# Cosine attention: query, key and value projections as plain fp32 matmuls instead of three rounded products

**Trace summary.** How to read it: one execution, slowest core, us unless ns; L and a number is a source line. 1 busy time by engine, 2 the same in 40 slices (tenths; PEclk the granted TensorE clock), 3 DMA queues, 4 the chain that set the end, 5 groups by cost and what they waited for, 6 DMA issues and landing times.

```text
span 1242.3 us, 27452 instructions
## 1 busy us (share of the span) xinstructions
PE 1076.6 (87%) x9673; PEld 805.1 (65%) x9696; DVE 746.1 (60%) x1771; ACT 420.5 (34%) x887; POOL 449.2 (36%) x863
## 2 busy tenths in 40 slices
PE   3588888888789999997599999899998999987974
PEld 2245555545578888886467777677776777765653
DVE  3568888872395444443346666556666666663676
ACT  1156666655432233322432222222222222210431
POOL 3167777665354334432422222212222222100344
PEclk7789999997699999999799999999999999997998
DMA  4655444423301111113100000000000000000011
GB/s 113 156 123 124 90 88 88 85 43 92 85 1 46 51 52 50 56 53 79 43 16 10 5 8 8 10 11 10 10 10 11 10 10 9 2 1 1 1 29 39
DMA packets 56413, 53.74 MB, mean 43 GB/s; under 512 B 8089, under 2 KB 47257, under 8 KB 56289
## 3 DMA queue, kind: packets, MB, share of 16 engines
q1 hardware_dynamic: 45780, 38.50, 13.3%
q0 software_dynamic: 4320, 8.86, 2.6%
q10 hardware_dynamic: 6192, 4.74, 1.3%
HBM read 36.50 MB, written 15.56 MB: 42 GB/s over the span
## 4 chain that ended last, share of the span: by engine, by line
PE 67%; DVE 16%; issue 6%; DMA 4%; POOL 3%; ACT 2%; SPq 1%; DVEq 0%; POOLq 0%; ACTq 0%
PE bank L1006 8%; PE bank L1029 7%; PE bank L984 6%; PE bank L925 5%; PE bank L1058 5%; PE bank L902 4%; PE bank L991 4%; PE bank L1034 4%; DVE nm L1183 3%; PE bank L700 3%; PE bank L912 3%; PE bank L1049 2%; DMA maxscr<-nmt 2%; DVE arenaB L1510 2%; PE bank L680 2%
## 5 line engine op out<-in xcount | busy, mean ns | idle before, releaser
L1486 DVE TENSOR_TENSOR ET<-bank,dtab 128x512 f32<-128x512 f32 x192 | 129.7, 684 | 115.5 <-PE bank L1006 115.2
L1183 DVE TENSOR_REDUCE nm<-bank 128x2 f32<-128x512 f32 (+1 forms) x192 | 123.2, 683 | 50.7 <-PE bank L661 50.0
L1669 ACT ACTIVATE ET<-bank 128x512 f32<-128x512 f32 x192 | 110.3, 597 | 99.2 <-PE bank L680 97.6
L1006 PE MATMUL bank<-arenaA 64*128 64x128 f32 (+1 forms) x1024 | 111.7, 347 | 22.1 <-DVE ET L1486 22.1
L984 PE MATMUL bank<-xt,wqkv 128*128 128x256 f32 x768 | 121.1, 299 | 10.5 <-POOL xt L2035 4.2
L1800 ACT ACTIVATE arenaB<-bank 128x512 f32<-128x512 f32 x64 | 38.3, 599 | 252.3 <-PE bank L1034 244.9
L984 PEld LDWEIGHTS bank<-xt,wqkv 128*128 128x128 f32 x768 | 99.6, 193 | 34.7 <-issue 22.2
L1006 PEld LDWEIGHTS bank<-arenaA 64*128 64x128 f32 x1024 | 76.4, 189 | 46.2 <-DVE ET L1486 17.2
L1974 POOL DMA_INDIRECT spare<-x,idx x71 | 67.2, 946 | 107.2 <-PE bank L890 101.2
L1029 PE MATMUL bank<-ET,arenaC 128*64 128x256 f32 (+1 forms) x1024 | 99.8, 338 | 0.0
L1811 ACT ACTIVATE arenaA<-bank,bq 128x256 f32<-128x256 f32 x128 | 61.0, 476 | 113.4 <-PE bank L984 113.4
(11 more groups left out here) (210 smaller groups left out, 2277.2 us busy)
## 6 DMA issues: line engine op xcount, KB each, us to landing
scr<-arenaC SPq DMA_DIRECT2D x16, 384.0 KB, 3.0
arenaA<-scr SPq DMA_DIRECT2D x32, 192.0 KB
y<-spare SPq DMA_DIRECT2D x71, 64.0 KB
arenaA<-scr SPq DMA_DIRECT2D x32, 128.0 KB
w<-in_w ACTq DMA_DIRECT2D x16, 256.0 KB, 4.8
arenaC<-in_xT SPq DMA_DIRECT2D x16, 128.0 KB, 2.7
arenaA<-scr SPq DMA_DIRECT2D x32, 64.0 KB
x<-X SPq DMA_DIRECT2D x4, 512.0 KB, 5.4
```

The lines of the kernel that those rows point to most:

```text
L1006: last = nc.tensor.matmul(bank[2 + odd][:, n * n_q:(n + 1) * n_q], QK[rows, b.rem % 2, 1, pair, k0:k0 + P], QK[rows, b.rem % 2, 0, pair, k ...
L1183: nc.vector.tensor_reduce(out, bank[2 + i % 2][:, :].rearrange("p (h k) -> p h k", k=keys), axis=AX.X, op=ALU.max, negate=True).then_inc(m ...
L1486: nc.vector.tensor_tensor(ET3[:, j, :].rearrange("p (h q) -> p h q", h=shape[1]), bank[2 + j % 2][:, :].rearrange("p (h q) -> p h q", h=sh ...
L1669: nc.scalar.activation(ET[:, 3 * g + u, :], bank[i % 2][:, :], ACT.Exp, scale=DK0 ** -0.5).then_inc(exp_done, 1)
```

**Old kernel.**

| | before |
|---|---|
| median of 3 runs | 1246.48 us (1244.92 to 1248.43) |
| profiled execution, its own time | 1244.02 us |
| its span | 1242.3 us |
| mean granted TensorE clock | 0.943 |
| TensorE matmul busy | 1076.6 us (87%) |
| TensorE weight loads busy (overlap) | 805.1 us (65%) |
| VectorE busy | 746.1 us (60%) |
| ScalarE busy | 420.5 us (34%) |
| GpSimd busy | 449.2 us (36%) |
| the chain that ended last | TensorE 67%, VectorE 16%, issue 6%, DMA 4% |
| query/key projection, L984: 768 matmuls | 121.1 us busy, 602 to 1090 us |
| value projection, L991: 192 matmuls | 61.3 us busy, 611 to 1102 us |

**Computes.**

```python
Q = (x @ Wq + bq).reshape(Bsz, Tlen, H, dh)      # Wq, Wk, Wv: 128 x 1024
K = (x @ Wk + bk).reshape(Bsz, Tlen, H, dh)
V = (x @ Wv + bv).reshape(Bsz, Tlen, H, dh)
Qp = jax.nn.relu(Q)
Kp = jax.nn.relu(K)
...
    num = jnp.einsum('bhi,bhij->bhj', qc, S_cos) + jnp.einsum('bhi,bhij->bhj', qs, S_sin)
    den = jnp.sum(qc * z_cos + qs * z_sin, axis=-1)
...
return out @ Wo + bo
```

**Modification.** Each unit's outputs are formed by one plain fp32 matmul on the weights as loaded and the tokens as copied: two matmuls for a query/key unit (six before), one for a value unit (three before). The split weights, their rounding on ScalarE and subtraction on VectorE, and GpSimd's two passes over the tokens of each sequence (with their small spacing operations) are gone. ScalarE now copies the transposed tokens from PSUM into one of two token buffers, once TensorE is done with the sequence that used it, and TensorE waits for that copy.

```diff
--- before.py
+++ after.py
@@ -312,12 +312,8 @@
         arenaA3 = sb("arenaA3", [P, 8192])
         ET3 = sb("ET3", [P, UNITS, 512])
 
-        wide = H1 * DH1
-        wqkv0 = sb("wqkv0", [P, 3, wide], F32R)
-
-        wqkv = [wqkv0, sb("wqkv1", [P, 3, wide], F32R)]
         spread_r = sb("spread_r", [P, 8, P], F32R)
-        xt3 = sb("xt3", [P, 2, 2, S], F32R)
+        xt3 = sb("xt3", [P, 2, S])
         recs = sb("recs", [P, 2, S], F32R)
 
         piece2 = carve(arena2)
@@ -450,13 +446,10 @@
         y_out = [sem(f"y_out{i}") for i in range(3)]
         yg_in = [sem(f"yg_in{i}") for i in range(2)]
 
-        xt3_done = sem("xt3_done")
         w_coarse = sem("w_coarse")
         w1_split = sem("w1_split")
         w1_fined = sem("w1_fined")
         xp_done = sem("xp_done")
-        w_fine = sem("w_fine")
-        wv_fine = sem("wv_fine")
         ones_step = sem("ones_step")
         p3_ready = sem("p3_ready")
         relu_done = sem("relu_done")
@@ -968,7 +961,7 @@
             def project3(b, j):
 
                 if j == 0:
-                    pe.wait_ge(xt3_done, b.count(2, 2))
+                    pe.wait_ge(c_copied, b.count(1, 1))
 
                 if j < 10:
                     wait(pe, relu_done, b.count(16, 2 * (j - 1)) if j >= 2 else 0)
@@ -977,19 +970,15 @@
                 if j >= 10:
                     pe.wait_ge(v3_done, b.count(4, j - 9))
                 ps = bank[j % 2]
-                x = xt3[:, b.rem % 2]
+                x = xt3[:, b.rem % 2, :]
                 if j < 8:
-                    for k in range(2):
-                        for n, (v, u) in enumerate(PRODUCTS):
-                            last = nc.tensor.matmul(ps[:, k * S:(k + 1) * S], wqkv[v][:, k, j * P:(j + 1) * P],
-                                                    x[:, u, :], start=(n == 0), stop=(n == 2))
+                    for k, w in enumerate((wq, wk)):
+                        last = nc.tensor.matmul(ps[:, k * S:(k + 1) * S], w[:, j * P:(j + 1) * P], x,
+                                                start=True, stop=True)
                 else:
-                    if b.fixed() and b.index() == 0 and j == 8:
-                        pe.wait_ge(wv_fine, 1)
                     i, half = divmod(j - 8, 2)
-                    for n, (v, u) in enumerate(PRODUCTS):
-                        last = nc.tensor.matmul(ps[:, :], x[:, u, i * P:(i + 1) * P],
-                                                wqkv[v][:, 2, half * 512:(half + 1) * 512], start=(n == 0), stop=(n == 2))
+                    last = nc.tensor.matmul(ps[:, :], x[:, i * P:(i + 1) * P], wv[:, half * 512:(half + 1) * 512],
+                                            start=True, stop=True)
                 last.then_inc(p3_ready, 1)
 
             def scores3(b, i):
@@ -1081,11 +1070,10 @@
                     if i in (3, 4) and b.valid():
                         weigh3(b, i - 3)
             cosformer(Batch(-1, 2))
-            pe.wait_ge(w_coarse, 3)
-            pe.wait_ge(w_fine, 2)
+            pe.wait_ge(w3_in, 13 * 16)
             cosformer(Batch(-1, 3))
 
-            pe.wait_ge(w_coarse, 4)
+            pe.wait_ge(w_coarse, 1)
             over_sequences(pe, 0, cosformer, end=B)
 
 
@@ -1448,14 +1436,7 @@
                                                    rstd[:, 2 + i:3 + i], ALU.subtract, ALU.mult)
                 last.then_inc(c_xn, 1)
 
-            def fine_weight(k, w, ready):
-                dve.wait_ge(t_down, TILES)
-                dve.wait_ge(w_coarse, k + 1)
-                nc.vector.tensor_tensor(wqkv[1][:, k, :], w[:, :], wqkv[0][:, k, :].bitcast(F32),
-                                        op=ALU.subtract).then_inc(ready, 1)
-
             def before_values():
-                fine_weight(2, wv, wv_fine)
                 dve.wait_ge(w3_in, 13 * 16)
                 dve.wait_ge(spread_in, 16)
                 dve.wait_ge(deq_step, 4)
@@ -1567,8 +1548,6 @@
                         add_bias3(nxt, j - 8)
                 if prev.valid():
                     residual3(prev)
-            fine_weight(0, wq, w_fine)
-            fine_weight(1, wk, w_fine)
             cosformer(Batch(-1, 2))
             before_values()
             over_sequences(dve, -1, cosformer, end=B)
@@ -1781,13 +1760,12 @@
             copy_result(TILES - 1)
 
             act.wait_ge(w3_in, 13 * 16)
-            for k, w in enumerate((wq, wk, wv)):
-                nc.scalar.activation(wqkv[0][:, k, :], w[:, :], ACT.Copy).then_inc(w_coarse, 1)
+
             def copy_sum(b):
                 act.wait_ge(c_xT, b.count(1, 1))
-                at = b.count(S)
-                x = XT[:, at:at + S] if b.fixed() else XT[:, bass.ds(at, S)]
-                nc.scalar.activation(x, bank[4][:, 0:S], ACT.Copy).then_inc(c_copied, 1)
+
+                wait(act, p3_ready, b.count(UNITS, -UNITS))
+                nc.scalar.activation(xt3[:, b.rem % 2, :], bank[4][:, 0:S], ACT.Copy).then_inc(c_copied, 1)
 
             def cosformer(b, beside={}):
                 nxt, prev = b.plus(1), b.plus(-1)
@@ -2022,17 +2000,6 @@
                     fetch_experts(nxt2)
                     finish_sum(nxt2)
 
-                    wait(pool, p3_ready, nxt2.count(UNITS, -UNITS))
-                    pool.wait_ge(c_copied, nxt2.count(1, 1))
-                    nc.gpsimd.tensor_tensor(beat[:, 0:1], mhalf[:, 0:1], mhalf[:, 0:1], op=ALU.add)
-                    at = nxt2.count(S)
-                    x = XT[:, at:at + S] if nxt2.fixed() else XT[:, bass.ds(at, S)]
-                    hi, lo = xt3[:, nxt2.rem % 2, 0, :], xt3[:, nxt2.rem % 2, 1, :]
-                    nc.gpsimd.tensor_copy(hi, x).then_inc(xt3_done, 1)
-
-                    pool.wait_ge(xt3_done, nxt2.count(2, 1))
-                    nc.gpsimd.tensor_tensor(beat[:, 0:1], mhalf[:, 0:1], mhalf[:, 0:1], op=ALU.add)
-                    nc.gpsimd.tensor_tensor(lo, x, hi.bitcast(F32), op=ALU.subtract).then_inc(xt3_done, 1)
                     keep_sum(nxt2)
                 if prev.valid():
                     deviations(ln3_step, prev.count(6, 6), rstd3_step, TPB, prev.count(2, 0))
```

**After the run.** Change in run time: +1.4%.

| | before | after |
|---|---|---|
| median of 4 runs each | 1247.45 us (1244.92 to 1248.97) | 1263.41 us (1262.89 to 1267.55) |
| ratio after / before | | 1.0137 (95% interval 1.0109 to 1.0165) |
| profiled execution, its own time | 1244.02 us | 1267.55 us |
| its span | 1242.3 us | 1265.8 us |
| mean granted TensorE clock | 0.943 | 0.943 |

The kernel became 1.4% slower, 16 us between the medians.

The account below looks back on a forecast made before the run. TensorE was taken to bound the cosine-attention stage. Terms of 19 us for 14 sequences, 2 us each for sequences 1 and 0, less 6 us at the start, were stated as about 16 us more: 1262 us, range 1249 to 1273 us.

Parts of the forecast that it names:

- That TensorE bounds the stage: Cosine-attention stage, about 617 to 1130 us: the chain of waits lies on TensorE except one stretch per sequence awaiting VectorE's reciprocals.
- That a unit grows by about 0.15 us: TensorE's projections: each of the 12 units per sequence grows by about 0.15 us with plain fp32 products.
- That the change-over of about 0.19 us stays: Query/key units on TensorE: about 0.19 us of 0.90 us is change-over from neighbouring matmuls, and remains with plain fp32.
- The prediction's strongest way to a faster kernel: TensorE's units: 0.19 us is exposed fp32r weight loading that plain fp32 hides; units stay 0.88 us, kernel 1238 us; faster 0.08.
- That nine of twelve units pay, and units 4 to 6 hide beside VectorE's reciprocals: Each steady sequence: TensorE's 1.26 us idle absorbs growth of units 4 to 6; nine units over 14 sequences add 19 us.
- That the first two sequences add 2 us each: Start of the stage: sequence 1 lacks the reciprocal wait, sequence 0 runs at the low clock; each adds 2 us.
- That 6 us are saved at the start: Ahead of the first sequences: removed weight splitting and GpSimd's token passes, which TensorE waits for, together save 6 us.
- The sum: Whole kernel: growth of 23 us less 6 us saved, stated as about 16 us more, so 1262 us.

**Why the prediction was right, and where it was off.**

The main cause of the result: the two plain fp32 matmuls of a query/key unit keep TensorE longer than the six fp32r matmuls that they replace, 0.86 against 0.71 us without the change-over, and TensorE bounds this stage. With only the products changed and all of the splitting kept, the kernel took 1269.72 us against 1245.57 us (ratio 1.0180, 1.0146 to 1.0215), more than the whole change brought (1263.41 against 1247.45 us, ratio 1.0137).

- *That TensorE bounds the stage.* It held. From one output projection to the next, a stretch that TensorE fills except beside VectorE's reciprocals, a sequence took 32.78 us before and 34.38 us after.
- *That a unit grows by about 0.15 us.* It held: 0.90 to 1.06 us for queries and keys, 0.89 to 1.06 us for values. The estimate rested on plain fp32 products of another line of the same kernel, the output projection, at 0.223 us for 128 columns; the new unit shows 0.86 / 4 = 0.215 us. The Trainium skill, "FP8 and Floating Point Precision", section "TensorE Precision Notes", has a true fp32 product go through the array in four passes. By an estimate from that, four passes of 256 columns at 2.4 GHz are 0.427 us; the trace agrees, with 0.86 us for two products.
- *That the change-over of about 0.19 us stays.* It held, and it was the point on which the other side hung. The prediction's strongest way to a faster kernel took these 0.19 us for exposed loading of fp32r weights, which plain fp32 would hide; units would then have stayed at 0.88 us. A plain unit takes 0.86 us behind the output projection, which has the same 128x128 tiles, and 1.06 us behind matmuls with 64-row or 32-column tiles, so the difference is there for plain fp32 too, 0.20 us. The Trainium skill, "TensorEngine Tiling (Array Packing)", section "Key Properties", says that a change of the tiling mode drains TensorE. The two durations agree with that; they do not show what happens in the 0.20 us.
- *That nine of twelve units pay, and units 4 to 6 hide beside VectorE's reciprocals.* This step was off by one unit. Units 5 and 6 hide: with plain products in these two alone a sequence stayed at 32.79 us, the idle time behind them fell from 1.22 to 0.92 us, and the kernel took 1245.22 us against 1245.57 us. Plain products in units 1 and 2 alone made a sequence 33.11 us and the kernel 1251.42 us. Unit 4 does not hide: VectorE multiplies the scores behind it before its second pass of reciprocals, and they are ready at 853.78 us, just when VectorE ends its first pass (853.82 us, before the change), so a longer unit 4 delays that pass. From the start of unit 4 to the scores behind the reciprocals it is 4.84 us before, 4.84 us with units 5 and 6 or units 1 and 2 plain, and 4.99 us where all units are plain. Ten units at 0.16 us are 1.60 us, which is what the chain shows; over 14 sequences that is 22 us where the prediction had 19. No kernel changed unit 4 alone.
- *That the first two sequences add 2 us each.* It held. In the kernel with only the products changed, the first unit of sequence 1 starts 16.9 us after that of sequence 0 (14.9 before), and that of sequence 2 another 25.4 us later (23.5 before).
- *That 6 us are saved at the start.* It was about 1 us too much. In the kernel after, from the experts' last result on ScalarE to the first projection it is 15.3 us where it was 18.0 us, so 2.7 us are saved ahead of sequence 0 where the prediction had 2 us for the weights and 1.7 us for the tokens. TensorE's start of sequence 1 follows the start of the token copy 0.65 us sooner (predicted 0.6), that of sequence 2 1.6 us sooner (predicted 1.7). Together that is 5.0 us. With three products on the coarse parts kept and the splitting left out, the kernel took 1238.07 us against 1245.57 us and gained about the same at the start, 3.5 us and some 1.5 us more that its trace lost to a stretch at a lower clock; its steady sequences stayed at 32.77 us.
- *The sum.* Its terms, 19, 2, 2 and less 6, make 17 us, not the 16 that it states. Measured they are 22.4, 2.0 and 1.85 us for the products and 5.0 us less at the start, 21.3 us. In the trace before, TensorE ran at a lower clock from 807 to 811 us, which made that trace some 1.5 us longer, so that 19.8 us should be seen between the two. From the experts' last result on ScalarE to the last value unit it was 517.7 us before and 537.0 us after, 19.3 us more; half a us stays open. The medians differ by 16 us, and the interval of the ratio allows 13.6 to 20.6 us; against the median of 27 runs of the kernel before, 1245.57 us, it is 17.8 us. Both misses, one unit too few and too much saved at the start, put the forecast too low, by some 4 us against the traces. The range was met because the mechanism and most terms were right; that the medians differ by just 16 us is luck.

**What to carry to other kernels.**

Fewer matmul instructions are not less TensorE time: compare the time of a whole group on TensorE, as a trace shows it for the same data type and tile shape, with the change-over between tile shapes taken apart from the products. Here three fp32r products of 256 columns (0.36 us) are shorter than one plain fp32 product (0.43 us), and what the rounding costs other engines is hidden except where the pipeline fills. Before multiplying a cost per unit by the number of units, follow the chain through each unit: the growth of one beside a wait is hidden only if nothing that ends the wait depends on it, as with units 5 and 6; where something does, as with unit 4, it is paid.

**What the runs showed of the hardware.**

- Behind a change of tile shape, both kinds of units take about 0.2 us more: fp32r 0.90 against 0.71 us, plain fp32 1.06 against 0.86 us.
- After TensorE had idled about 14 us ahead of the stage, the granted clock in the kernel after was 0.50, the level of 1.2 GHz, from 603 to 609 us, 0.77 in the next 2 us and then 1.00, the level of 2.4 GHz. The first four units took 6.69 us, 1.67 us each, where a unit takes 0.86 to 1.06 us later on. In the kernel before, after 15 us of idling, the clock was 0.50 from 602 to 606 us and 0.96 in the next 2 us, and the first four units took 4.80 us. Why the low clock lasted longer in the kernel after is not shown.
- A wait of 2 us in the middle of the stage can be followed by the lower clock or not. After 1.98 us of idling the kernel before had 0.57 from 807 to 811 us, which cost about 1.5 us; the kernel with only the products changed had 0.58 from 645 to 649 us after 2.09 us, which cost as much. The kernel after idled 2.00 us at the same place of its loop and kept 1.00 from 818 to 822 us.
